# A two-layer graph convolution with residual and layer norm: some gathers moved from GpSimd to single rows on SP

## The chip, the core and the metric

The kernel runs on one core of a Trainium2 chip. The metric is the device time of one execution in microseconds (us); before the change the median of three runs is 1244.72 us (1244.22 to 1245.06). Five engines work side by side, each with its own queue, and meet only at semaphores: TensorE (PE; PEld is its weight load), VectorE (DVE), ScalarE (ACT), GpSimd (POOL) and SyncE (SP), which computes nothing here and issues DMAs. A "q" behind an engine's name (SPq, POOLq) means its queue's own instructions.

## The reference

There are N = 100,000 nodes with 96 features, x, and E = 25,000 edges with 32 features each; the edges are sorted by destination. Two layers of the same form follow one another, and then a residual and a norm:

```
msg = x[src] @ W_msg + edge_attr @ W_edge         # one row for each edge
agg = segment_max(msg, dst)                       # nodes with no edge: 0
c   = leaky_relu(agg + x @ W_root + b)            # slope 0.01
c1  = layer 1 of x;  c2 = layer 2 of c1 (same src, dst, edge_attr)
out = layernorm(x + c2)                           # over the 96 features
```

All is float32.

## The kernel before

**Two sorts of work.** Most nodes have no edge coming in, so their rows need only the products with W_root. The kernel does this dense work for all N rows, in NQ = 98 pairs of blocks of 1024 rows (`load_pair`, `store_pair`, `layer1`, `layer2` and the functions named `dense_...`), and does the edges apart. The edges are padded from 25,000 to 25,088 and cut into NT = 196 tiles of 128, four tiles (TPC) to a chunk, NCH = 49 chunks of 512. The last tile, number 195, holds 40 real edges and 88 of padding. At the end the rows of nodes with edges are scattered over the dense result.

**Three stages.** In stage A, for each chunk, GpSimd gathers the rows x[src] with four indirect DMAs (`gather_src`, one for each tile of 128 rows), TensorE transposes them (`forward`), multiplies with the weights, and VectorE's scan along the sorted edges forms the running maximum for each destination. In stage S the maxima are scattered to a table in DRAM, `agg1_table`, which ScalarE's queue has filled with zeros, 49 chunks of four scatters. In stage B the second layer gathers the first layer's maxima of the sources from this table (`gather_src` again), and rows of x for two ends: the source side keeps its root product from A in DRAM, and for the destinations of the edges (`gather_dst`, with the indices `own_i`) x is gathered to `g_dst`. After B the finished edge rows are scattered to `out`.

**GpSimd's order** is written out by hand: the 49 x 4 gathers of A, with the g_dst gathers of chunks 0 to 6 in between (`EARLY`); 49 x 4 scatters to the table; the g_dst gathers of chunks 7 to 9; a wait until every scatter has landed (`sc_t`); then for each chunk of B four gathers of g_src and, four chunks ahead, four of g_dst; then 49 x 4 scatters to `out`, each chunk of which waits until SP has reported that the dense rows below it are stored (`s_stored`). g_src has RS = 6 buffers of a chunk, so a gather waits until TensorE has transposed the chunk six before it (`a_t`, `b_t`); g_dst has RD = 10.

**SP's order** is one queue: after the constants, in each tick of A (one for each chunk) the loads of edge features and mask, the store of the kept root product (`keep_root`), and the tick's dense steps; 14 of the 98 dense steps lie in A, 35 in the 49 ticks of S, 25 in the 49 of B, the rest behind. A dense step d loads pair d + 2 once buffers are free (lines 339 and 343), stores pair d - 3 once it is normed (354), then waits until pair d - 4 has landed in `out` and adds one to `s_stored` (362). Stage B adds `load_back`, which loads the kept roots.

TensorE's, VectorE's and ScalarE's queues follow the same ticks: the chunk's edge work with the tick's dense steps in between. TensorE and VectorE wait for a chunk of g_dst by its semaphore `l_dst` (64 for four tiles).

Of the kernel before, what the change touches and what calls it, by code (L numbers as in the profile page):

```python
# [4 lines left out]
P = 128  # L5
# [28 lines left out]
NM = 25  # L34
VROWS = 2
AHEAD = 4
LAND = 8
FLIGHT = 3
ZA = 25
# [16 lines left out]
EARLY = {t: (t - 8) // 5 for t in range(8, 8 + 5 * (RD - SEAM), 5)}  # L56


def gnn_kernel(nc, x, xt, src, dst, dst_next, dst_row, dst_prev, aside, eat,
               w1m, w1e, w1r, b1, w2m, w2e, w2r, b2, out):  # L60
    f32 = mybir.dt.float32
    i32 = mybir.dt.int32
# [15 lines left out]
    with ctx:  # L78
# [21 lines left out]

        src_i = sb("src_i", [P, NT], i32)
        own_i = sb("own_i", [P, NT], i32)
        dst_i = sb("dst_i", [P, NT], i32)
        dst_n = sb("dst_n", [P, NT], i32)
        end_i = sb("end_i", [P, NT], i32)
# [44 lines left out]
        s_ident0 = sem("s_ident0")  # L150
        s_ident = sem("s_ident")
        s_epsc = sem("s_epsc")
        s_zero = sem("s_zero")
        s_ones = sem("s_ones")
        s_prep = sem("s_prep")
# [65 lines left out]
        def cols(j):  # L221
            return slice(j * P, (j + 1) * P)
# [1 line left out]
        def row(j):  # L224
            return slice(j * D, (j + 1) * D)

        def slot(landed, k):
            return landed[k * TPC:(k + 1) * TPC]

        def half(h):  # L230
            return slice(h * CH, (h + 1) * CH)
# [10 lines left out]
        @block.gpsimd  # L242
        def _(pool):
            nc.gpsimd.memset(ident[:, :], 0.0).then_inc(s_ident0, 1)
            pool.wait_ge(s_ident0, 1)
            nc.gpsimd.affine_select(out=ident[:, :], in_=ident[:, :], compare_op=ALU.not_equal,
                                    fill=1.0, base=0, pattern=[[-1, P]],
                                    channel_multiplier=1).then_inc(s_ident, 1)

            def gather_src(rows, c, e):  # L250
                for r in range(TPC):
                    t = c * TPC + r
                    if e < RS:
                        pass
                    elif e - RS < NCH:
                        pool.wait_ge(a_t, e - RS + 1)
                    else:
                        pool.wait_ge(b_t, e - RS - NCH + 1)
                    if e >= FLIGHT:
                        pool.wait_ge(l_src[(e - FLIGHT) % RS * TPC + r], 16 * ((e - FLIGHT) // RS + 1))  # L260
                    nc.gpsimd.indirect_dma_start(  # L261
                        out=g_src[:, e % RS, row(r)], out_offset=None, in_=rows,
                        in_offset=bass.IndirectOffsetOnAxis(ap=src_i[:, t:t + 1], axis=0),
                    ).then_inc(l_src[e % RS * TPC + r], 16)

            def gather_dst(c, e):
                for r in range(TPC):
                    t = c * TPC + r
                    if c >= RD:
                        pool.wait_ge(e_u, c - RD + 1)  # L270
                    pool.wait_ge(l_src[(e - FLIGHT + 1) % RS * TPC + r], 16 * ((e - FLIGHT + 1) // RS + 1))
                    nc.gpsimd.indirect_dma_start(  # L272
                        out=g_dst[:, c % RD, row(r)], out_offset=None, in_=x,
                        in_offset=bass.IndirectOffsetOnAxis(ap=own_i[:, t:t + 1], axis=0),
                    ).then_inc(l_dst[c % RD], 16)

            def scatter(rows, c, landed, rows_done):
                for r in range(TPC):
                    t = c * TPC + r
                    pool.wait_ge(rows_done, c + 1)  # L280
                    if t >= LAND:
                        pool.wait_ge(landed[t % LAND], 16 * (t // LAND))
                    nc.gpsimd.indirect_dma_start(  # L283
                        out=rows, out_offset=bass.IndirectOffsetOnAxis(ap=end_i[:, t:t + 1], axis=0),
                        in_=nat[:, t, :], in_offset=None).then_inc(landed[t % LAND], 16)

            pool.wait_ge(s_src, 16)

            for c in range(NCH):
                gather_src(x, c, c)  # L290
                if c in EARLY:
                    pool.wait_ge(s_prep, 12)
                    gather_dst(EARLY[c], c)

            for c in range(NCH):
                last = (c + 1) * TPC - 1
                pool.wait_ge(s_zeroed, nc.gpsimd.value_load(zone_i[P - 1:P, last:last + 1], min_val=1, max_val=NZ))
                pool.sem_inc(s_open, 1)
                pool.wait_ge(s_open, c + 1)
                scatter(table, c, sc_t, a_nc)  # L300
            pool.wait_ge(s_zeroed, NZ)
            for c in range(RD - SEAM, RD):
                gather_dst(c, NCH)
            for k in range(LAND):
                pool.wait_ge(sc_t[k], 16 * ((NT + LAND - 1 - k) // LAND))

            for c in range(NCH):
                gather_src(table[0:N, :], c, NCH + c)
                if RD <= c + AHEAD < NCH:
                    gather_dst(c + AHEAD, NCH + c)  # L310

            for c in range(NCH):
                last = (c + 1) * TPC - 1
                pool.wait_ge(s_stored, nc.gpsimd.value_load(pair_i[P - 1:P, last:last + 1], min_val=1, max_val=NQ))
                pool.sem_inc(s_under, 1)
                pool.wait_ge(s_under, c + 1)
                scatter(out, c, sc_o, e_done)

        @block.sync
        def _(sp):  # L320
# [3 lines left out]
            sp.dma_start(row_d[:, :], dst_row).then_inc(s_index, 16)  # L324
            sp.dma_start(row_p[:, :], dst_prev).then_inc(s_index, 16)
            sp.dma_start(aside_i[:, :], aside).then_inc(s_index, 16)
            for to, of in ((wm1[0:D, :], w1m), (wm1[D:P, :], w1e), (wr1[0:D, :], w1r), (b1c[:, :], b1),
                           (wm2[0:D, :], w2m), (wm2[D:P, :], w2e), (wr2[0:D, :], w2r),
                           (wr1[D:D + 1, :], b1.rearrange("d o -> o d")),
                           (wr2[D:D + 1, :], b2.rearrange("d o -> o d"))):  # L330
                sp.dma_start(to, of).then_inc(s_const, 16)
# [32 lines left out]
            def dense(steps):  # L364
                for d in steps:
                    load_pair(d + 2)
                    store_pair(d - 3)

            def load_edges(c, e, product_done, scan_done):
                k = e % R  # L370
                if c >= R:
                    sp.wait_ge(product_done, c - R + 1)
                    sp.wait_ge(scan_done, c - R + 1)
                sp.dma_start(xe[D:P, k, :], eat[c]).then_inc(l_ea[k], 16)
                sp.dma_start(mask[:, k, :], mask_c[c].to_broadcast([D, CH])).then_inc(l_mask[k], 16)
# [13 lines left out]
            for t in range(NCH):  # L389
                if t + 2 < NCH:  # L390
                    load_edges(t + 2, t + 2, a_r, a_scan)
                if t >= 1:
                    keep_root(t - 1)
                dense(STEPS_A[t])
            keep_root(NCH - 1)
            for t in range(NCH):
                dense(STEPS_S[t])

            def load_back(c):
                if c >= NCH:  # L400
# [13 lines left out]
            for t in range(NCH):  # L414
                load_back(t + 2)
                dense(STEPS_B[t])
            dense(range(LATE, NQ + 3))
            stored(NQ - 1)
            for k in range(YR):
# [5 lines left out]
        def _(pe):  # L425
            pe.wait_ge(s_ident, 1)
            pe.wait_ge(s_const, 9 * 16)
            pe.wait_ge(s_ones, 3)

            def forward(rows, done, landed=(), count=0):  # L430
                for r in range(TPC):
                    if landed:
                        pe.wait_ge(landed[r], count)
                    last = nc.tensor.transpose(ps_t[0:D, cols(r)], rows[:, row(r)], ident[:, :])  # L434
                last.then_inc(done, 1)

            def product(ps, w, t, done):
# [37 lines left out]
            for t in range(NCH):  # L475
                k = t % R
                if t >= 1:
                    pe.wait_ge(a_xe, t)
                forward(g_src[:, t % RS, :], a_t, slot(l_src, t % RS), 16 * (t // RS) + 16)
                dense(STEPS_A[t], 0)  # L480
                if t >= 1:
                    maxima_back(t - 1)
# [27 lines left out]
            for c in range(NCH + 1):  # L510
                e = NCH + c
                k = e % R
                if c < NCH:
                    if c >= 1:
                        pe.wait_ge(b_xd, c)
                    else:
                        pe.wait_ge(a_xe, NCH)
                    forward(g_src[:, e % RS, :], b_t, slot(l_src, e % RS), 16 * (e // RS) + 16)
                    dense(STEPS_B[c], 0)
                else:  # L520
                    dense(STEPS_B[c], 0)
# [2 lines left out]
                    sums_back(c - 1)  # L524
                if c < NCH:
                    pe.wait_ge(l_dst[c % RD], 64 * (c // RD) + 64)
                    pe.wait_ge(b_z1, c + 1)
                    forward(g_dst[:, c % RD, :], b_own)
                    dense(STEPS_B[c], 1)
                    pe.wait_ge(b_c1, c + 1)  # L530
                    pe.wait_ge(l_ea[k], 16 * (e // R) + 16)
# [170 lines left out]
        def _(dve):  # L702
# [3 lines left out]
            V.memset(xtb[D:D + 1, :, :], 1.0).then_inc(s_ones, 1)  # L706
            V.memset(c1t[D:D + 1, :, :], 1.0).then_inc(s_ones, 1)
            V.memset(c1d[D:D + 1, :, :], 1.0).then_inc(s_ones, 1)
            dve.wait_ge(s_index, 5 * 16)
            V.tensor_tensor(row_m[:, :], row_d[:, :], row_p[:, :], ALU.is_equal).then_inc(s_prep, 1)  # L710
            V.tensor_tensor(eq_c[:, :], dst_i[:, :], dst_n[:, :], ALU.is_equal).then_inc(s_prep, 1)
# [144 lines left out]
            def edge_y(c):  # L856
                dve.wait_ge(b_nc, c + 1)
                dve.wait_ge(l_dst[c % RD], 64 * (c // RD) + 64)
                u = ps_n[:, 0:TPC * D]
                V.scalar_tensor_tensor(out=u, in0=u, scalar=SLOPE, in1=g_dst[:, c % RD, :],  # L860
                                       op0=ALU.mult, op1=ALU.add).then_inc(e_u, 1)
# [86 lines left out]
```

## Time and profile before

| | |
|---|---|
| median of three runs | 1244.72 us (1244.22 to 1245.06) |
| the profiled execution | 1244.21 us |
| its span, first to last instruction | 1242.4 us |
| mean granted TensorE clock, as a share of full speed | 0.732 |
| mean DMA rate | 200 GB/s |
| stage A, GpSimd's gathers | 3 to 283 us |
| stage S, GpSimd's scatters to the table | 283 to 531 us |
| stage B, GpSimd's gathers | 546 to 987 us |
| final scatters to `out` | 987 to 1235 us |

Stages are read from the timeline of GpSimd; the other engines come somewhat later. Read the table with the rows below: a busy share is busy time over the span, and idle time of an engine counts only where that engine sets when something ends. In rows, `L261` is line 261 of the kernel, `g_src<-in_x,src_i` says what is written from what, and an arrow `<-` before another engine's name says what ended the idle time or wait.

### The profile page before, as it was taken

The page shows a single profiled execution, that of the slowest core. Times are in us where ns is not written, and L with a number is a line of the kernel's source. Part 1 is how long each engine was busy: PE and PEld are TensorE (multiplying, and loading weights), DVE is VectorE, ACT ScalarE, POOL GpSimd, SP SyncE. Part 2 cuts the span into 40 slices and gives each one's busy share as a digit, 9 for nine tenths or more (in the row PEclk, how much of TensorE's full clock was granted, in tenths as well). Part 3 has the DMA queues.
Part 4 walks back from the last instruction along what each step waited for, and adds up shares of the span by engine and source line. Part 5 has one row for each costly group of instructions (what it writes and reads, how often), then busy time and mean ns, then how long its engine had stood idle before and what let it go on. Part 6 is the DMA issues. An engine that isn't in the chain of part 4 may idle for free.

```text
span 1242.4 us, 17632 instructions
## 1 busy us (share of the span) xinstructions
PE 1025.8 (83%) x4312; PEld 687.0 (55%) x4312; DVE 822.9 (66%) x1879; ACT 691.8 (56%) x1669; POOL 933.9 (75%) x986
## 2 busy tenths in 40 slices
PE   4778687788999999928988989889898898999930
PEld 2344343345666666616666666666665665666620
DVE  4454354557777777719868777777877777777740
ACT  2354354566666666606656566565666667666640
POOL 7777777777777777777777777777777777777775
PEclk9988788898555555559879888887888885555555
DMA  7877778789999777745565655546555536767620
GB/s 208 263 243 228 216 237 262 232 261 346 380 385 380 258 214 209 225 136 143 152 163 125 165 129 160 160 126 165 135 156 146 146 115 190 228 206 216 188 85 32
DMA packets 105949, 248.96 MB, mean 200 GB/s; under 512 B 26640, under 2 KB 27536, under 8 KB 105848
## 3 DMA queue, kind: packets, MB, share of 16 engines
q1 hardware_dynamic: 67432, 161.21, 42.6%
q0 software_dynamic: 31360, 48.23, 15.4%
q10 hardware_dynamic: 7056, 38.40, 8.1%
q8 instruction: 36, 0.59, 0.2%
q14 instruction: 65, 0.53, 0.1%
HBM read 141.94 MB, written 105.80 MB: 199 GB/s over the span
## 4 chain that ended last, share of the span: by engine, by line
PE 36%; DMA 19%; issue 13%; ACT 13%; POOL 13%; DVE 3%; POOLq 1%; DVEq 0%; ACTq 0%; SPq 0%
DMA agg_table<-nat,end_i 10%; DMA g_src<-in_x,src_i 7%; PE ps L448 7%; PE ps_z L458 7%; ACT yo L605 6%; POOL g_src L261 5%; PE ps_m L438 4%; PE ps_n L505 4%; PE ps_n L506 4%; POOL agg_table L283 4%; PE ps_t L434 4%; PE ps_r L542 2%; POOL out L283 2%; ACT nat L672 2%; DMA out<-nat,end_i 2%
## 5 line engine op out<-in xcount | busy, mean ns | idle before, releaser
L458 PEld LDWEIGHTS ps_z<-wr,c1t 97*128 97x128 f32 x1568 | 305.3, 277 | 141.8 <-issue 115.8
L458 PE MATMUL ps_z<-wr,c1t 97*128 97x96 f32 x1568 | 301.7, 359 | 6.0 <-DVE yo L781 5.9
L448 PE MATMUL ps<-xtb,wr 97*96 97x512 f32 x392 | 303.9, 870 | 0.0
L605 ACT ACTIVATE yo<-yo,shift,rstd 128x96 f32<-128x96 f32 x638 | 238.0, 456 | 0.5 <-DVE shift L755 0.5
L283 POOL DMA_INDIRECT out<-nat,end_i x196 | 188.2, 960 | 59.8 <-issue 37.5
L283 POOL DMA_INDIRECT agg_table<-nat,end_i x196 | 188.0, 959 | 59.8 <-issue 51.0
L261 POOL DMA_INDIRECT g_src<-in_x,src_i x196 | 185.3, 946 | 61.0 <-issue 51.2
L261 POOL DMA_INDIRECT g_src<-agg_table,src_i x196 | 186.0, 949 | 59.8 <-issue 52.1
L272 POOL DMA_INDIRECT g_dst<-in_x,own_i x196 | 185.7, 948 | 59.7 <-issue 56.1
L774 DVE TENSOR_TENSOR c1t<-ps,c1t 96x512 f32<-96x512 f32 x196 | 134.4, 686 | 79.4 <-ACT c1t L579 79.3
L739 DVE TENSOR_TENSOR_SCAN mx<-mask,mx,ps_m 96x512 f32<-96x512 f32 x96 | 122.1, 1272 | 85.9 <-PE ps_m L438 85.8
L579 ACT ACTIVATE c1t<-ps 96x512 f32<-96x512 f32 x196 | 115.1, 587 | 87.4 <-PE ps L448 87.2
L438 PE MATMUL ps_m<-xe,wm 128*96 128x512 f32 x196 | 130.9, 757 | 33.4 <-ACT xe L571 26.2
L505 PE MATMUL ps_n<-wr,c1d 97*128 97x96 f32 x392 | 91.2, 321 | 57.9 <-DVE c1d L904 57.9
L766 DVE SCALAR_TENSOR_TENSOR ps_z<-ps_z,xn 128x384 f32<-128x384 f32 x196 | 110.7, 565 | 38.5 <-ACT yo L588 38.0
L588 ACT ACTIVATE yo<-ps_z 128x384 f32<-128x384 f32 x196 | 94.5, 482 | 61.1 <-PE ps_z L458 53.4
L434 PE MATMUL ps_t<-ident,g_src 128*96 128x128 f32 x392 | 69.9, 291 | 65.7 <-DMA g_src<-in_x,src_i 31.1
L505 PEld LDWEIGHTS ps_n<-wr,c1d 97*128 97x128 f32 x392 | 74.5, 230 | 77.5 <-DVE c1d L904 71.8
L792 DVE BATCH_NORM_STATS2 stat<-yo 128x6 f32<-128x192 f32 x392 | 112.7, 350 | 2.5
L434 PEld LDWEIGHTS ps_t<-ident,g_src 128*96 128x96 f32 x392 | 48.8, 133 | 108.9 <-issue 68.9
L781 DVE TENSOR_TENSOR yo<-ps_z,yo 128x384 f32<-128x384 f32 x196 | 106.6, 544 | 0.1
L506 PE MATMUL ps_n<-ident,mx 96*128 96x96 f32 x392 | 92.3, 325 | 0.0
(60 smaller groups left out, 1153.3 us busy)
## 6 DMA issues: line engine op xcount, KB each, us to landing
xtb<-in_xt SPq DMA_DIRECT2D x98, 384.0 KB, 5.7
xn<-in_x SPq DMA_DIRECT2D x97, 384.0 KB, 6.0
out<-yo SPq DMA_DIRECT2D x97, 384.0 KB, 6.5
agg_table<-zero ACTq DMA_DIRECT2D x48, 768.0 KB, 7.0
mask<-mask_row SPq DMA_DIRECT2D x98, 192.0 KB, 4.9
root_keep<-rt SPq DMA_DIRECT2D x49, 192.0 KB, 4.1
rt<-root_keep SPq DMA_DIRECT2D x49, 192.0 KB
xe<-in_eat SPq DMA_DIRECT2D x98, 64.0 KB, 3.5
```

The lines of the kernel that those rows point to most:

```text
L261: nc.gpsimd.indirect_dma_start(out=g_src[:, e % RS, row(r)], out_offset=None, in_=rows, in_offset=bass.IndirectOffsetOnAxis(ap=src_i[:, t: ...
L272: nc.gpsimd.indirect_dma_start(out=g_dst[:, c % RD, row(r)], out_offset=None, in_=x, in_offset=bass.IndirectOffsetOnAxis(ap=own_i[:, t:t + ...
L283: nc.gpsimd.indirect_dma_start(out=rows, out_offset=bass.IndirectOffsetOnAxis(ap=end_i[:, t:t + 1], axis=0), in_=nat[:, t, :], in_offset=N ...
L434: last = nc.tensor.transpose(ps_t[0:D, cols(r)], rows[:, row(r)], ident[:, :])
L438: nc.tensor.matmul(ps[0:D, :], w, t, start=True, stop=True).then_inc(done, 1)
L448: nc.tensor.matmul(ps_1[0:D, h, :], wr1[:, :], xtb[:, k, half(h)], start=True, stop=True).then_inc(d_1, 1)
L458: last = nc.tensor.matmul(ps_z[:, h, row(j)], c1t[:, q % 2, cols(h * HJ + j)], wr2[:, :], start=True, stop=True)
L505: nc.tensor.matmul(ps_n[:, row(r)], c1d[:, c % 2, cols(r)], wr2[:, :], start=True, stop=False)
L506: last = nc.tensor.matmul(ps_n[:, row(r)], mx2[:, c % 2, cols(r)], ident[0:D, 0:D], start=False, stop=True)
L605: last = nc.scalar.activation(yo[:, q % YR, row(j)], yo[:, q % YR, row(j)], ACT.Identity, bias=shift[:, q % 2, j:j + 1], scale=rstd[:, q % ...
L739: V.tensor_tensor_scan(mx[:, c % 2, :], mask[:, mk, :], ps_m[0:D, :], first, ALU.min, ALU.max).then_inc(done, 1)
L774: V.tensor_tensor(t, ps_1[0:D, h, :], t, ALU.max).then_inc(d_c1, 1)
```

## The change

GpSimd leaves out six of its indirect DMAs, and SP moves the rows that they would have moved, each with a DMA of its own of 96 numbers. Tiles 3, 7 and 11 of g_dst (the last tile of chunks 0, 1 and 2: 384 rows, OWN_ROWS) are moved by SP in A (eight rows in every fourth tick) and S (six rows in each tick). Of tile 195 SP moves only the 40 real rows, three times: x[src] in A and table rows in B, eight at a time into a tile of their own, `g_rest`, and x[dst] near the end of B into g_dst. The indices come from a small tensor `src_rest` or from `row_d`, and are loaded to SP's registers up to eight at a time (fewer where a tile, a row of `row_d` or a tick ends). `g_rest` is cleared once by VectorE. The gathers ahead of the tiles left out raise `l_dst` by 32, so that its count stays 64; TensorE and VectorE wait for the new semaphores as well. In the diff, `forward` becomes two functions that do the same transposes.

```
+        def src_landed(e, r):
+            skipped = r == TPC - 1 and e >= NCH - 1 and e % RS == (NCH - 1) % RS
+            return 16 * (e // RS + (0 if skipped else 1))
+        def own_by_rows(t):
+            return t == NT - 1 or (t % TPC == TPC - 1 and t // TPC * P < OWN_ROWS)
...
@@ gather_src
+                    if t == NT - 1:
+                        continue
@@ gather_dst
+                    if own_by_rows(t):
+                        continue
...
-                    ).then_inc(l_dst[c % RD], 16)
+                    ).then_inc(l_dst[c % RD], 32 if own_by_rows(t + 1) else 16)
@@ SP
+            sp.dma_start(src_r[:, :], src_rest).then_inc(s_rest, 16)
...
+            def rows_at(index):
+                return nc.values_load_multi_w_load_instructions(
+                    index, engines=[mybir.EngineType.SP], min_val=0, max_val=N - 1,
+                    skip_runtime_bounds_check_because="sources and destinations of real edges are rows of x")[1]
+            def own_rows(i, end):
+                end = min(end, OWN_ROWS)
+                while i < end:
+                    c, p = i // P, i % P
+                    e = c * CH + (TPC - 1) * P + p
+                    n = min(STEP, end - i, P - p, NT - e % NT)
+                    values = rows_at(row_d[e // NT:e // NT + 1, e % NT:e % NT + n])
+                    for k in range(n):
+                        sp.dma_start(g_dst[p + k:p + k + 1, c, row(TPC - 1)],
+                                     x[bass.ds(values[k], 1), :]).then_inc(r_own, 16)
+                    i += n
+            def rest_rows(i, n, index, rows, where, landed):
+                values = rows_at(index)
+                for k in range(n):
+                    sp.dma_start(where[i + k:i + k + 1, :], rows[bass.ds(values[k], 1), :]).then_inc(landed, 16)
@@ SP, stage A, in tick t behind dense(STEPS_A[t])
+                if t == 0:
+                    sp.wait_ge(s_rest, 16)
+                    sp.wait_ge(s_ones, 4)
+                if t % STEP == 0 and t < REST:
+                    rest_rows(t, STEP, src_r[0:1, t:t + STEP], x, g_rest, r_src)
+                if t % 4 == 3:
+                    own_rows(ROWS_A * (t - 3), ROWS_A * (t + 1))
@@ SP, stage S, behind dense(STEPS_S[t])
+                own_rows(first + ROWS_S * t, first + ROWS_S * (t + 1))
@@ SP, stage B, behind dense(STEPS_B[t])
+                if t == 0:
+                    for k in range(LAND):
+                        sp.wait_ge(sc_t[k], 16 * ((NT + LAND - 1 - k) // LAND))
+                    sp.wait_ge(a_t, NCH)
+                if t % STEP == 0 and t < REST:
+                    rest_rows(t, STEP, src_r[0:1, t:t + STEP], table[0:N, :], g_rest, r_back)
+                if t == NCH - 8:
+                    sp.wait_ge(e_u, NCH - RD)
+                if NCH - 8 <= t < NCH - 8 + REST // STEP:
+                    i = (t - NCH + 8) * STEP
+                    e = (NT - 1) * P + i
+                    rest_rows(i, STEP, row_d[e // NT:e // NT + 1, e % NT:e % NT + STEP], x,
+                              g_dst[:, (NCH - 1) % RD, row(TPC - 1)], r_dst)
@@ TensorE, chunk c of B, ahead of the transposes of g_dst (VectorE the same in edge_y)
+                    if c == 0:
+                        pe.wait_ge(r_own, 16 * OWN_ROWS)
+                    if c == NCH - 1:
+                        pe.wait_ge(r_dst, 16 * REST)
@@ VectorE, at the start
+            V.memset(g_rest[:, :], 0.0).then_inc(s_ones, 1)
```

REST is 40, ROWS_A 2, ROWS_S 6, OWN_ROWS 384, STEP 8.

## Rows read from the trace of the kernel before

**Rows 1.** The page, busy us of each engine (share of span), x instructions.

```profile
PE 1025.8 (83%) x4312; PEld 687.0 (55%) x4312; DVE 822.9 (66%) x1879; ACT 691.8 (56%) x1669; POOL 933.9 (75%) x986
```

**Rows 2.** Groups by line, POOL: count, busy us, mean ns, idle before and releasers.

```profile
L283 POOL DMA_INDIRECT out<-nat,end_i x196 | 188.2, 960 | 59.8 <-issue 37.5 <-DMA out<-nat,end_i 19.8 <-SPq L362 1.2
...
L261 POOL DMA_INDIRECT g_src<-agg_table,src_i x196 | 186.0, 949 | 59.8 <-issue 52.1 <-PE ps_t L434 4.6 <-DMA g_src<-agg_table,src_i 3.0
L272 POOL DMA_INDIRECT g_dst<-in_x,own_i x196 | 185.7, 948 | 59.7 <-issue 56.1 <-DVE ps_n L860 2.7 <-DMA g_src<-in_x,src_i 0.6
L261 POOL DMA_INDIRECT g_src<-in_x,src_i x196 | 185.3, 946 | 61.0 <-issue 51.2 <-PE ps_t L434 4.6 <-DMA g_src<-in_x,src_i 3.7
```

**Rows 3.** Waits of POOL: line waited, releaser, us in total, times, longest us.

```profile
POOL agg_table L283 <- issue: 51.0, 167, 0.4
...
POOL g_src L261 <- PE ps_t L434: 9.2, 30, 0.3
```

**Rows 4.** Timeline of POOL: start us, us long, instruction, idle before it and releaser.

```profile
2.99 1.11 POOL L261 DMA_INDIRECT g_src<-in_x,src_i  x1 [1.51 <-DMA src_i<-in_src]
...
281.76 0.94 POOL L261 DMA_INDIRECT g_src<-in_x,src_i  x1 [0.30 <-issue]
...
529.62 0.95 POOL L283 DMA_INDIRECT agg_table<-nat,end_i  x1 [0.30 <-issue]
...
545.91 0.94 POOL L261 DMA_INDIRECT g_src<-agg_table,src_i  x1 [0.30 <-issue]
...
576.10 0.95 POOL L261 DMA_INDIRECT g_src<-agg_table,src_i  x1 [0.30 <-PE ps_t L434]
...
985.84 0.94 POOL L261 DMA_INDIRECT g_src<-agg_table,src_i  x1 [0.30 <-issue]
...
1230.01 0.96 POOL L283 DMA_INDIRECT out<-nat,end_i  x1 [0.30 <-issue]
...
1233.79 0.95 POOL L283 DMA_INDIRECT out<-nat,end_i  x1 [0.30 <-issue]
```

**Rows 5.** Line 331, two bias rows loaded by SP: issue ns min/median/max.

```profile
L331 SPq DMA_DIRECT2D wr<-in_b x2: 223/276/329, 6.8 to 7.2; - x2
```

**Rows 6.** Line 297, POOL's load of one index to a register: ns min/median/max.

```profile
L297 POOLq TENSOR_LOAD <-zone_i x49: 295/351/1661, 272.4 to 517.6; - x49
L297 POOLq FUSED_REGOPS  x49: 147/147/181, 273.0 to 517.9; - x49
```

**Rows 7.** Waits of SP's queue from 285 to 530 us.

```profile
SPq L343 <- DVE yo L781: 77.6, 22, 4.2
SPq L362 <- DMA out<-yo: 61.6, 18, 6.5
SPq L354 <- DVE yo L802: 15.8, 23, 1.3
SPq L352 <- ACT yo L605: 12.9, 21, 0.6
SPq L380 <- ACT rt L640: 3.3, 2, 3.0
SPq L339 <- PE ps L448: 0.7, 3, 0.3
```

**Rows 8.** Timeline of PE around the start of stage B.

```profile
525.14 1.91 PE L448 MATMUL ps<-xtb,wr 97*96 97x512 f32 x2
548.52 0.42 PE L434 MATMUL ps_t<-ident,g_src 128*96 128x128 f32 x1 [21.47 <-DMA g_src<-agg_table,src_i]
...
552.19 0.45 PE L434 MATMUL ps_t<-ident,g_src 128*96 128x128 f32 x1 [0.84 <-DMA g_src<-agg_table,src_i]
```

**Rows 9.** Line 362, SP's reports of stored pairs: ns, first and last start us.

```profile
L362 SPq EVENT_SEMAPHORE  x98: 17/17/17, 107.5 to 1200.3; - x98
```

**Rows 10.** Waits of ACT from 286 to 410 us.

```profile
ACT yo L588 <- DMA out<-yo: 7.0, 6, 3.0
```

**Rows 11.** Waits of SP's queue from 30 to 285 us.

```profile
SPq L380 <- ACT rt L640: 152.8, 40, 9.1
```

More of the change, by code:

```diff
@@ L36 @@
 AHEAD = 4
+REST = E - (NT - 1) * P
+ROWS_A = 2
+ROWS_S = 6
+OWN_ROWS = 3 * P
+STEP = 8
+assert REST % STEP == 0 and (NT - 1) * P // NT == (E - 1) // NT
 LAND = 8
@@ L56, with gnn_kernel @@
 EARLY = {t: (t - 8) // 5 for t in range(8, 8 + 5 * (RD - SEAM), 5)}
-def gnn_kernel(nc, x, xt, src, dst, dst_next, dst_row, dst_prev, aside, eat,
+def gnn_kernel(nc, x, xt, src, src_rest, dst, dst_next, dst_row, dst_prev, aside, eat,
                w1m, w1e, w1r, b1, w2m, w2e, w2r, b2, out):
@@ L102, in gnn_kernel @@
         own_i = sb("own_i", [P, NT], i32)
+        src_r = sb("src_r", [1, REST], i32)
+        g_rest = sb("g_rest", [P, D])
         dst_i = sb("dst_i", [P, NT], i32)
@@ L152, in gnn_kernel @@
         s_epsc = sem("s_epsc")
+        s_rest = sem("s_rest")
+        r_own = sem("r_own")
+        r_src = sem("r_src")
+        r_back = sem("r_back")
+        r_dst = sem("r_dst")
         s_zero = sem("s_zero")
@@ L225, in row @@
             return slice(j * D, (j + 1) * D)
-        def slot(landed, k):
-            return landed[k * TPC:(k + 1) * TPC]
+        def src_landed(e, r):
[3 more added lines that the diff above has]
+            return t == NT - 1 or (t % TPC == TPC - 1 and t // TPC * P < OWN_ROWS)
         def half(h):
@@ L259, in gather_src @@
                     if e >= FLIGHT:
-                        pool.wait_ge(l_src[(e - FLIGHT) % RS * TPC + r], 16 * ((e - FLIGHT) // RS + 1))
+                        pool.wait_ge(l_src[(e - FLIGHT) % RS * TPC + r], src_landed(e - FLIGHT, r))
                     nc.gpsimd.indirect_dma_start(
@@ L268, in gather_dst @@
                     t = c * TPC + r
+                    if own_by_rows(t):
+                        continue
                     if c >= RD:
                         pool.wait_ge(e_u, c - RD + 1)
-                    pool.wait_ge(l_src[(e - FLIGHT + 1) % RS * TPC + r], 16 * ((e - FLIGHT + 1) // RS + 1))
+                    pool.wait_ge(l_src[(e - FLIGHT + 1) % RS * TPC + r], src_landed(e - FLIGHT + 1, r))
                     nc.gpsimd.indirect_dma_start(
@@ L394, in _ @@
                 dense(STEPS_A[t])
+                if t == 0:
[5 more added lines that the diff above has]
+                    own_rows(ROWS_A * (t - 3), ROWS_A * (t + 1))
             keep_root(NCH - 1)
+            first = ROWS_A * (NCH // 4 * 4)
             for t in range(NCH):
                 dense(STEPS_S[t])
+                own_rows(first + ROWS_S * t, first + ROWS_S * (t + 1))
             def load_back(c):
@@ L427, in _, with forward_src, forward_dst @@
             pe.wait_ge(s_const, 9 * 16)
-            pe.wait_ge(s_ones, 3)
-            def forward(rows, done, landed=(), count=0):
+            pe.wait_ge(s_ones, 4)
+            def forward_src(e, rest, done):
                 for r in range(TPC):
-                    if landed:
-                        pe.wait_ge(landed[r], count)
-                    last = nc.tensor.transpose(ps_t[0:D, cols(r)], rows[:, row(r)], ident[:, :])
+                    if e % NCH == NCH - 1 and r == TPC - 1:
+                        pe.wait_ge(rest, 16 * REST)
+                        rows = g_rest[:, :]
+                    else:
+                        pe.wait_ge(l_src[e % RS * TPC + r], src_landed(e, r))
+                        rows = g_src[:, e % RS, row(r)]
+                    last = nc.tensor.transpose(ps_t[0:D, cols(r)], rows, ident[:, :])
+                last.then_inc(done, 1)
+            def forward_dst(c, done):
+                for r in range(TPC):
+                    last = nc.tensor.transpose(ps_t[0:D, cols(r)], g_dst[:, c % RD, row(r)], ident[:, :])
                 last.then_inc(done, 1)
@@ L478, in _ @@
                     pe.wait_ge(a_xe, t)
-                forward(g_src[:, t % RS, :], a_t, slot(l_src, t % RS), 16 * (t // RS) + 16)
+                forward_src(t, r_src, a_t)
                 dense(STEPS_A[t], 0)
@@ L517, in _ @@
                         pe.wait_ge(a_xe, NCH)
-                    forward(g_src[:, e % RS, :], b_t, slot(l_src, e % RS), 16 * (e // RS) + 16)
+                    forward_src(e, r_back, b_t)
                     dense(STEPS_B[c], 0)
@@ L526, in _ @@
                     pe.wait_ge(l_dst[c % RD], 64 * (c // RD) + 64)
+                    if c == 0:
+                        pe.wait_ge(r_own, 16 * OWN_ROWS)
+                    if c == NCH - 1:
+                        pe.wait_ge(r_dst, 16 * REST)
                     pe.wait_ge(b_z1, c + 1)
-                    forward(g_dst[:, c % RD, :], b_own)
+                    forward_dst(c, b_own)
                     dense(STEPS_B[c], 1)
@@ L858, in edge_y @@
                 dve.wait_ge(l_dst[c % RD], 64 * (c // RD) + 64)
+                if c == 0:
+                    dve.wait_ge(r_own, 16 * OWN_ROWS)
+                if c == NCH - 1:
+                    dve.wait_ge(r_dst, 16 * REST)
                 u = ps_n[:, 0:TPC * D]
@@ L932 @@
     arrays = dict(
-        x=x, xt=xt, src=column(src_p), dst=column(dst_p[1:EP + 1]), dst_next=column(dst_p[2:EP + 2]),
+        x=x, xt=xt, src=column(src_p), src_rest=src_p[(NT - 1) * P:E].reshape(1, REST), dst=column(dst_p[1:EP + 1]), dst_next=column(dst_p[2:EP + 2]),
         dst_row=dst_p[1:EP + 1].reshape(P, NT), dst_prev=dst_p[0:EP].reshape(P, NT),
```

## The prediction

> **What bounds the kernel now.** I read the busy times first, then GpSimd's instructions grouped by line, then the waits of its queue, and last its timeline. The busy times mislead: TensorE stands at 83% and GpSimd (POOL) at 75% [rows 1]. But by line POOL's work is five groups of 196 indirect DMAs, each some 0.95 us long, with about 60 us of idle time in front of each group, put down to "issue" and not to another engine [rows 2]. The waits say the same: once the first indices are there, none before a POOL instruction is longer than 0.4 us, and where TensorE frees a buffer the wait is 0.3 us, as long as the ordinary gap [rows 3]. So POOL does nothing but issue. The timeline gives its pitch: in stage A (gathers of x) 224 DMAs start between 2.99 and 281.76 us, 278.77 / 223 = 1.250 us each; in stage B, 352 DMAs between 545.91 and 985.84 us, 439.93 / 351 = 1.253 us each [rows 4]. 980 DMAs at 1.25 us are 1225 us of the span of 1242.4 us. The chain of waits spreads its shares over many engines, since it changes engine wherever two arrive together; it is no guide here.
>
> The dense work (TensorE, VectorE, ScalarE, and SP, which moves its tiles) runs beside POOL and meets it at two places. Before stage B TensorE ends its last product of stage S at about 527.0 us and sits idle 21.47 us, until the first gather of B has landed at 548.5 us [rows 8]. At the end SP reports the last dense rows as stored at 1200.3 us [rows 9], while POOL starts the last chunk of its final scatter, which needs them, at 1230.01 us [rows 4].
>
> **What is removed.** POOL leaves out six indirect DMAs: three tiles of g_dst (tiles 3, 7 and 11) and the last tile of g_src in stage A, the last tile of g_src and of g_dst in stage B. In A that is 4 x 1.250 = 5.00 us, in B 2 x 1.253 = 2.51 us, together 7.51 us. Each removed slot is a full pitch, as nothing but the DMA's own 0.95 us and the gap of 0.30 us stands in it.
>
> Does the next thing come late? Stage S's scatters start 5 us earlier; no row of them has a wait beyond the ordinary gap. At the start of B the first reuse of a gather buffer is at 576.10 us, and TensorE had emptied it at 552.19 + 0.45 = 552.64 us: 23.5 us of slack [rows 4, 8]. TensorE, which waits for POOL there, comes 5 us earlier as well. At the end the slack is 1230.0 - 1200.3 = 29.7 us; POOL coming 7.5 us earlier leaves 22.2 us even if the dense work gained nothing. So POOL's 7.5 us reach the end.
>
> The gathers whose right neighbour is left out (tiles 2, 6, 10, 194) add 32 to their semaphore instead of 16. No row shows such an increment. A gain has no cause; the cost is between nothing and a whole slot, 4 x 1.25 = 5.0 us. I take nothing, as the number is one operand of an instruction that is issued anyway; both ends stay in the range. The Trainium skill (DMA: Bandwidth & Descriptors, "Why a DMA increments its semaphore by 16 and not by 1") says that for a larger multiple of 16 Pool itself adds the excess; by it the four issues are longer by that write. No run here shows it, and it is a rival below.
>
> **What is added.** SP gets 504 row moves: 40 rows in A, 40 and 40 in B, and 384 destination rows, of which 96 in A and 288 in S; and 78 loads of up to eight indices: 17 in A, 51 in S, 10 in B. All stand in SP's one queue with the dense loads and stores. For a row moved by SP the trace has two cases, of 223 and 329 ns (two bias rows of 384 bytes) [rows 5]. A row address taken from a register needs arithmetic; POOL's one register operation takes 147 ns [rows 6]. Low end 0.223, high end 0.329 + 0.147 = 0.476; I take 0.223 + 0.147 = 0.37 us, as rows follow rows. A load of one index on POOL takes 295 ns at least, 351 in the median, 1661 at most [rows 6]. For up to eight the low end is 0.295; the high end is one after another at the median: 288 / 51 = 5.65 values x 0.351 = 1.98 us in S. I take 1.0 us, between the median and the longest single load.
>
> Only S is tight. There SP's queue waits 77.6 + 61.6 + 15.8 + 12.9 + 3.3 + 0.7 = 171.9 us of some 241 [rows 7]. Added are 288 x 0.37 + 51 x 1.0 = 157.6 us: it fits, barely. Low end 288 x 0.223 + 51 x 0.295 = 79 us; high end 288 x 0.476 + 51 x 1.98 = 238 us, an overrun of 66 us. (All values at the longest load, 1.661 us, would make 615 us; with a median of 0.351 I leave that out.) What hides an overrun: the 21.5 us in which TensorE waits for POOL, and then, since only POOL sets the end, the smaller of the two slacks above, 23.5 - 5.0 = 18.5 us at the buffers (22.2 us at the end). So up to 40 us of delay in S cost nothing: 171.9 + 40 = 212 us of added work. Behind the row moves wait SP's loads of x and xt and stores of y; ScalarE already waits 7.0 us for stores in the first half of S [rows 10], so a small delay shows there first.
>
> The Trainium skill (Runtime: NRT & Kernel Launch, "Instruction fetch mechanics") puts a register load at about 200 ns a register even in bulk, which speaks against eight for the price of one. By it S would hold 288 x (0.37 + 0.2) = 164 us, an estimate that still fits. The trace's single load of 295 ns is above the figure; no run so far loads several.
>
> In A the 136 rows and 17 loads make 136 x 0.37 + 17 = 67 us against 152.8 us in which SP waits there for one row of ScalarE's work alone [rows 11]; the delay of one burst, 8 x 0.37 + 1.0 = 4 us, falls on work that follows POOL. In B 80 rows and ten loads make 40 us in 440. The new wait at B's start (all scatters landed) holds behind it the loads of chunk 3 and of the next dense pair, both for later than the first gathers, for which POOL waits for the same landing. The wait for e_u near the end of B stands behind loads that need later work. The new waits of TensorE and VectorE for r_own come out with SP's end of S. One more load and one memset at the start are under a microsecond, beside POOL's first gathers. Beyond POOL's slots the net is nothing.
>
> **Sum.** The profiled execution took 1244.21 us (span 1242.4): 1244.21 - 7.51 = 1236.7, span 1234.9. The median of the runs, 1244.72, is 0.5 us above the profiled one, so I predict 1237.2 us.
>
> **Rivals.**
> *SP is the bound in S.* The indices come one after another and each row costs its upper price: overrun 66 us, 40 of it hidden, 26 us late: 1237.2 + 26 = 1263 us, slower. It decides from 212 us of added work on (0.74 us for a row with its share of the load), and is slower than before from about 219 us on. For it: SP's issues in S have no row with a register address, and the room is 54 us over my estimate. Against it: the two single rows are short, and a value at 0.351 us with 0.37 for the row makes 208 us, which is still hidden.
> *The increment of 32 takes a slot.* Then 7.5 - 5.0 = 2.5 us are left: 1242.2 us. The skill's sentence above speaks for it; that other POOL instructions beside the DMAs do not widen its 0.30 us gap speaks against.
> *It doesn't do what it says:* the slots left out come back as waits of POOL for what SP now moves: about 1244.7 us. Against it: POOL waits for none of the new semaphores, and the slacks above.
>
> **How the numbers follow.** Forecast 0.72; SP bound in S 0.18; increment 0.06; no effect 0.04. A measurement of this kernel tells no change from about 0.2%, 2.5 us. Faster by more: 0.72, half of the increment case (which lies on the border) and 0.01 of the first rival with a small overrun, 0.76. Within: 0.03 + 0.04 + 0.01 = 0.08. Slower: 0.16. The forecast's own range is 1235 to 1239 us. The whole range goes from 1235 to 1250 us: it takes in the increment, no effect and the milder third of SP's overrun, and leaves out some 0.13.
>
> **What would show it.** Right: POOL has 974 indirect DMAs at a pitch of 1.25 us, S's scatters start near 278 us, B's first gather near 541 us, the last scatter near 1226 us, and no POOL wait over 0.5 us. SP's waits in S shrink to some 15 us, its row moves are 0.2 to 0.35 us, the loads about 1 us. Wrong: TensorE's last product of S ends after about 567 us (SP bound), POOL waits for PE ps_t or for stored rows by microseconds, or tiles 2, 6, 10 and 194 take about 2 us instead of 0.95.

## The result: 1277.9 us, slower by 2.65%

The changed kernel takes 1277.9 us in the median (1274.81 to 1280.69), beside 1244.46 us (1243.93 to 1245.23) for the kernel before on the same chip: a ratio of 1.0265, with a 95% interval of 1.0252 to 1.0277. The prediction was 1237.2 us with a range up to 1250: wrong in the direction. The rival that SP becomes the bound in stage S is the one that happened, at 1278 us and not at its 1263.

The page of the profile after, busy time and the span in 40 slices (tenths busy):

```profile
span 1274.3 us, 19222 instructions
...
PE 1034.8 (81%) x4312; PEld 691.4 (54%) x4312; DVE 822.7 (65%) x1880; ACT 694.4 (54%) x1669; POOL 928.3 (73%) x980
...
PE   4777777788776788885988988988988988999990
POOL 7777777777777777761577777777777777777775
```

POOL does 974 + 6 instructions in place of 986, so the six DMAs are gone. But slices 18 and 19, counted from 0 (573 to 637 us), show a hole in POOL's row that the row before the change did not have. The groups by line put a number on it (instructions, busy us, mean ns, idle before and its releasers), to be read beside [rows 2]:

```profile
L280 POOL DMA_INDIRECT g_src<-agg_table,src_i x195 | 184.6, 947 | 83.0 <-issue 54.8 <-PE ps_t L504 27.0 <-DMA g_src<-agg_table,src_i 1.2
L280 POOL DMA_INDIRECT g_src<-in_x,src_i x195 | 184.3, 945 | 60.7 <-issue 46.7 <-DMA g_src<-in_x,src_i 8.2 <-PE ps_t L504 4.0
L293 POOL DMA_INDIRECT g_dst<-in_x,own_i x192 | 182.4, 950 | 74.3 <-issue 54.9 <-DVE ps_n L944 18.2 <-DMA g_src<-in_x,src_i 1.2
```

POOL's timeline has the places, to be read beside [rows 4]:

```profile
278.00 0.98 POOL L304 DMA_INDIRECT agg_table<-nat,end_i  x1 [0.30 <-issue]
...
540.75 0.94 POOL L280 DMA_INDIRECT g_src<-agg_table,src_i  x1 [0.30 <-issue]
...
569.58 0.94 POOL L280 DMA_INDIRECT g_src<-agg_table,src_i  x1 [0.30 <-issue]
594.45 0.94 POOL L280 DMA_INDIRECT g_src<-agg_table,src_i  x1 [23.92 <-PE ps_t L504]
...
615.23 0.94 POOL L293 DMA_INDIRECT g_dst<-in_x,own_i  x1 [16.08 <-DVE ps_n L944]
...
1265.71 0.95 POOL L304 DMA_INDIRECT out<-nat,end_i  x1 [0.30 <-issue]
```

Up to 569.58 us all goes as predicted: S's scatters start at 278.00 us and B's first gather at 540.75, 5 us earlier than before. Then POOL waits twice, 23.92 us for TensorE to empty the first g_src buffer and 16.08 us for VectorE to release the first g_dst buffer. Less the ordinary 0.30 us each, that is 39.4 us; the six DMAs saved 7.5; 39.4 - 7.5 = 31.9 us, and the span went from 1242.4 to 1274.3 us, by 31.9. These two waits are the whole loss.

TensorE is late because it starts B late. In its timeline, beside [rows 8]:

```profile
587.94 2.02 PE L523 MATMUL ps<-xtb,wr 97*96 97x512 f32 x2 [2.72 <-DMA xtb<-in_xt]
...
593.12 1.06 PE L504 MATMUL ps_t<-ident,g_src 128*96 128x128 f32 x4
```

There is no idle time in front of B's first transposes any more: the dense work of S ends at 593.1 us and not at 527.0, 66 us later, and on its way waits for xtb tiles from SP. ScalarE waits for SP's stores as well: in S 80.0 us in place of 7.0 [rows 10]. SP itself waits for almost nothing from 285 to 545 us, where it waited 171.9 us before (285 to 530 us) [rows 7]; these are all of its waits there (us in total, times, longest):

```profile
SPq L376 <- DVE yo L882: 1.2, 2, 1.0
SPq L365 <- DVE yo L861: 0.9, 3, 0.5
SPq L361 <- PE ps L523: 0.8, 2, 0.6
SPq L384 <- DMA out<-yo: 0.3, 1, 0.3
```

So SP's queue is full from end to end of S. What fills it, by line (ns min/median/max; line 392 is the load of indices, line 404 the move of a destination row):

```profile
L392 SPq TENSOR_LOAD <-row_d x68: 517/1699/4877, 33.0 to 1028.3; - x68
L392 SPq TENSOR_LOAD <-src_r x10: 694/725/2122, 19.7 to 899.2; - x10
...
L404 SPq FUSED_REGOPS  x384: 37/37/42, 34.7 to 595.7; - x192
L404 SPq MOVE g_dst<-in_x x384: 29/29/29, 34.7 to 595.7; - x192
L404 SPq DMA_DIRECT2D g_dst<-in_x x384: 224/228/957, 34.8 to 595.8; - x192
```

A row is cheap and mostly regular: arithmetic of 37 ns, a move of 29, a DMA issue of 228 in the median (957 at most), some 0.41 us from one to the next. Over all 288 rows of S it is 0.47 us in the mean, as some issues last longer. A load is dear and irregular. SP's timeline shows where (only DMA issues are listed, so a load is the gap before a group of rows):

```profile
543.15 0.33 SPq L361 DMA_DIRECT2D xtb<-in_xt  x1
543.53 0.42 SPq L365 DMA_DIRECT2D xn<-in_x  x1
544.06 0.37 SPq L376 DMA_DIRECT2D out<-yo  x1
547.57 2.38 SPq L404 DMA_DIRECT2D g_dst<-in_x  x6
550.00 0.33 SPq L361 DMA_DIRECT2D xtb<-in_xt  x1
```

Between the store's issue, which ends at 544.43 us, and the first row at 547.57 lie 3.1 us, almost all of it one load. Taken one by one, the 40 loads right behind a store last 2.44 us in the median, the 16 behind a row 1.13 us, and the eight in quiet stretches behind a mask load 0.73 us, though those fetch eight values and the others mostly six.

### The profile page after: what moved, and what is told of

Its sections match the earlier page's. It is cut to its first block, busy times and chain, and to the rows that moved or that the text cites. A ratio compares the mean times of both kernels' runs of the same rounds, so it can differ in the third digit from the quotient of the medians.

```text
span 1274.3 us, 19222 instructions
## 1 busy us (share of the span) xinstructions
PE 1034.8 (81%) x4312; PEld 691.4 (54%) x4312; DVE 822.7 (65%) x1880; ACT 694.4 (54%) x1669; POOL 928.3 (73%) x980
## 4 chain that ended last, share of the span: by engine, by line
PE 32%; DMA 18%; SPq 13%; issue 12%; ACT 11%; POOL 8%; DVE 4%; POOLq 1%; ACTq 0%; DVEq 0%
DMA out<-nat,end_i 7%; DMA g_src<-in_x,src_i 7%; SPq L392 5%; POOL out L304 5%; PE ps_m L513 5%; SPq L404 5%; PE ps L523 5%; ACT yo L684 5%; PE ps_n L580 4%; PE ps_z L533 4%; PE ps_n L581 4%; POOL g_src L280 2%; PE ps_t L509 2%; PE ps_r L621 2%; ACT nat L751 2%
## 5 line engine op out<-in xcount | busy, mean ns | idle before, releaser
L523 PE MATMUL ps<-xtb,wr 97*96 97x512 f32 x392 | 307.3, 879 | 54.6 <-DMA xtb<-in_xt 54.4
L293 POOL DMA_INDIRECT g_dst<-in_x,own_i x192 | 182.4, 950 | 74.3 <-issue 54.9
L819 DVE TENSOR_TENSOR_SCAN mx<-mask,mx,ps_m 96x512 f32<-96x512 f32 x96 | 122.1, 1272 | 91.9 <-PE ps_m L513 91.9
L523 PEld LDWEIGHTS ps<-xtb,wr 97*96 97x96 f32 x392 | 70.0, 230 | 60.7 <-DMA xtb<-in_xt 60.0
```

The costliest lines, as they stand in the source:

```text
L293: nc.gpsimd.indirect_dma_start(out=g_dst[:, c % RD, row(r)], out_offset=None, in_=x, in_offset=bass.IndirectOffsetOnAxis(ap=own_i[:, t:t + ...
L523: nc.tensor.matmul(ps_1[0:D, h, :], wr1[:, :], xtb[:, k, half(h)], start=True, stop=True).then_inc(d_1, 1)
L819: V.tensor_tensor_scan(mx[:, c % 2, :], mask[:, mk, :], ps_m[0:D, :], first, ALU.min, ALU.max).then_inc(done, 1)
```

## Experiments

The theory (Q in the texts on record): in S, SP's queue has 172 us to give; rows and loads together take more, the dense loads and stores come late, TensorE enters B late, and POOL loses more at the buffers than it saved. Rivals are named in each.

**Only the last tile by SP.**

```
-OWN_ROWS = 3 * P
+OWN_ROWS = 0        # and without the two waits for r_own
```

> No destination rows by SP (OWN_ROWS 0); only the last tile's 40 rows in three passes. GpSimd leaves out three slots of 1.25 us. Theory Q (SP's queue is full in stage S, by 288 rows at 0.41 us and 51 loads at 2.0 us): nothing is added in S, so the saving of 3.75 us comes through, 1240.7 us. Rival E (GpSimd's saving is lost on the way to the end whatever SP does): 1244.5 us.

Measured: 1241.46 us (1240.5 to 1243.05) beside 1244.87 us, ratio 0.9973 (0.9963 to 0.9983), 3.4 us less. Rival E falls: what POOL leaves out does reach the end. Three slots give 3.75 us by the prediction's price of a slot, and the interval (0.17% to 0.37%, 2.1 to 4.6 us) holds it.

**Rows without loads.**

```
-                    values = rows_at(row_d[e // NT:e // NT + 1, e % NT:e % NT + n])
...
-                                     x[bass.ds(values[k], 1), :]).then_inc(r_own, 16)
+                                     x[256 * (i + k):256 * (i + k) + 1, :]).then_inc(r_own, 16)
```

> All row moves stay, but the 384 destination rows are taken from fixed addresses, so their register loads and address arithmetic are gone (which rows land there is not the reference's). Theory Q: 288 rows x 0.27 us = 78 us in S against 172 us of SP's waits, no delay, 1237 us. Rival R (the many one-row DMAs hold up the dense tiles' transfers in the DMA rings, loads of registers are harmless): as slow as the change, about 1278 us.

Measured: 1236.91 us (1236.65 to 1237.62), ratio 0.9936 (0.9921 to 0.9951). All 504 row moves are there; the 288 of S take 120 us by the trace, not the 78 expected, and still the full 7.5 us arrive. TensorE starts B in time, with an idle gap in front of it again:

```profile
546.43 1.09 PE L503 MATMUL ps_t<-ident,g_src 128*96 128x128 f32 x4 [17.51 <-DMA g_src<-agg_table,src_i]
```

Rival R, that the one-row DMAs hold up the dense transfers, falls.

**Blocks in place of rows.**

```
-                    for k in range(n):
-                        sp.dma_start(g_dst[p + k:p + k + 1, c, row(TPC - 1)],
-                                     x[bass.ds(values[k], 1), :]).then_inc(r_own, 16)
+                    sp.dma_start(g_dst[p:p + n, c, row(TPC - 1)], x[i:i + n, :]).then_inc(r_own, 16 * n)
```

> The register loads stay, but each group of rows is one DMA of a block of x (values of those rows are not the reference's). Theory Q: 51 loads x 2.0 us + 51 blocks x 0.4 us = 122 us in S, below 172, so about 1237 to 1241 us. Rival R: no one-row DMAs, 1237 us. If the loads alone are the bound in S: over 1250 us.

Measured: 1237.57 us (1237.29 to 1238.0), ratio 0.9943. But the trace holds only 15 register loads, all for the last tile and none for the 384 destination rows: the program keeps no load whose value nothing uses. So this run had neither the loads nor the single rows in S, and tells nothing of loads. The run after the next one keeps the loads.

**Loads one tick ahead.**

```
             for t in range(NCH):
                 dense(STEPS_S[t])
-                own_rows(first + ROWS_S * t, first + ROWS_S * (t + 1))
+                own_moves(held)        # rows of this tick, indices loaded a tick ago
+                held = own_loads(first + ROWS_S * (t + 1), first + ROWS_S * (t + 2)) if t + 1 < NCH else []
```

> The same rows and loads as in the change, but in S each tick's indices are loaded one tick ahead, right behind the row moves instead of right behind a store. Theory Q with the finding that a load behind a row takes 0.98 us and one behind a store 2.4 us: the loads fall to some 1.0 us, 51 us, with 118 us of rows 169 us in S, and the time to 1237 to 1248 us. Rival P (a load has its price wherever it stands): no change, 1278 us.

Measured: 1255.07 us (1253.13 to 1255.85), ratio 1.0079 (1.0064 to 1.0095). It lies between the two: 23 us better than the change, 7 to 18 us worse than Q expected. The same 51 loads of S, moved behind the rows, take 73.6 us in place of 110.1; the median of all loads from row_d fell from 1699 ns to 1148:

```profile
L392 SPq TENSOR_LOAD <-row_d x68: 315/1148/3360, 32.5 to 1007.1; - x68
```

So the same loads cost less at another place, and rival P falls. They did not fall to the 1.0 us expected, but to 1.44 us in the mean. The rows took back a part: their 288 issues lasted 0.33 us in the mean in place of 0.28, longest for the 34 that now stand right behind a store (0.49), and the rows of S took 151 us in place of 136. 73.6 + 151 are 224 us, more than the 172, and SP's queue was still full. B starts at 572.29 us.

**Loads with one row each.**

```
-                    for k in range(n):
-                        sp.dma_start(g_dst[p + k:p + k + 1, c, row(TPC - 1)],
-                                     x[bass.ds(values[k], 1), :]).then_inc(r_own, 16)
+                    sp.dma_start(g_dst[p:p + n - 1, c, row(TPC - 1)], x[i:i + n - 1, :]).then_inc(r_own, 16 * (n - 1))
+                    sp.dma_start(g_dst[p + n - 1:p + n, c, row(TPC - 1)],
+                                 x[bass.ds(values[n - 1], 1), :]).then_inc(r_own, 16)
```

> All 78 register loads stay; of each group of destination rows only the last is moved by its index, the others as one block from fixed addresses (so their values are not the reference's). Theory Q: in S 51 loads at 2.0 to 2.4 us and 51 x (0.41 + 0.45) us of moves, 146 to 166 us against 172 us of SP's waits, so a delay of TensorE of at most 20 us and 1237 to 1242 us. If the loads alone are what fills SP: over 1250 us.

Measured: 1236.52 us (1236.3 to 1237.09), ratio 0.9935 (0.992 to 0.995). All 78 loads are in the trace, and as dear as in the change:

```profile
L392 SPq TENSOR_LOAD <-row_d x68: 658/1666/6254, 34.4 to 973.2; - x68
```

Yet nothing is lost. TensorE ends S at 537.73 + 1.91 = 539.64 us, 12.6 us later than before, but still ahead of B's first gather:

```profile
537.73 1.91 PE L523 MATMUL ps<-xtb,wr 97*96 97x512 f32 x2
547.19 0.42 PE L504 MATMUL ps_t<-ident,g_src 128*96 128x128 f32 x1 [7.54 <-DMA g_src<-agg_table,src_i]
```

Loads with few rows fit into S, rows alone fit; only both together do not. That is a queue with a limit, not a transfer or an instruction that does harm by itself.

**g_dst gathered three chunks ahead in place of four.**

```
-AHEAD = 4
+AHEAD = 3
```

> The change with g_dst gathered three chunks ahead in place of four (AHEAD). Theory B (the second wait of GpSimd in stage B, 16 us at the first reuse of a g_dst buffer, is part of the price): that gather stands one chunk of eight slots, 10 us, later in the queue, so 6 to 10 us come back, about 1268 to 1272 us. Rival (what counts is TensorE's late start of B, and the wait moves to the next buffer): about 1278 us.

Measured: 1275.16 us (1269.81 to 1277.88), ratio 1.0251 (1.0235 to 1.0267); the median lies between theory B's 1268 to 1272 us and the rival's 1278, and the times overlap with those of the change, so the times do not decide. The profile of the fastest of them says where the wait went. The wait for VectorE is gone, and POOL waits twice for TensorE:

```profile
591.61 0.94 POOL L280 DMA_INDIRECT g_src<-agg_table,src_i  x1 [21.27 <-PE ps_t L504]
...
607.82 0.94 POOL L280 DMA_INDIRECT g_src<-agg_table,src_i  x1 [11.52 <-PE ps_t L504]
```

The two waits are 32.2 us above the ordinary gaps, 7.2 less than in the change; in this execution B also started 2.8 us earlier (590.27 us). Most of the second wait moved to the next buffer, as the rival said; some 4 us may be a gain, which one profile does not settle.

**The same six tiles, spread and loaded ahead.**

```
-ROWS_A = 2
-ROWS_S = 6
+OWN_A = 192
...
-                if t % 4 == 3:
-                    own_rows(ROWS_A * (t - 3), ROWS_A * (t + 1))
+                if t % 2 == 1:
+                    own_rows(4 * (t - 1), 4 * (t + 1))
...
+            held = []
             for t in range(NCH):
                 dense(STEPS_S[t])
-                own_rows(first + ROWS_S * t, first + ROWS_S * (t + 1))
+                own_moves(held)
+                held = own_loads(OWN_A + 4 * t, OWN_A + 4 * (t + 2)) if t % 2 == 0 else []
```

> The same six tiles, with 192 destination rows in A and 192 in S in place of 96 and 288, eight at a time in every second tick, and in S the indices loaded behind the rows of the tick before. Theory Q: in S 25 loads at some 1.3 us and 192 rows at 0.41 us, 111 us of 172; in A 232 rows and 29 loads, 130 us of 154: no delay, all of the 7.5 us, 1237 to 1239 us. Rival (any row work on SP beside the dense loads costs time): over 1242 us.

Measured: 1236.74 us (1236.69 to 1237.89) beside 1244.99 us, ratio 0.9938 (0.9924 to 0.9952). Every row of the change is moved with its right index, and the whole 7.5 us arrive. POOL's wait for the first g_src buffer of B is an ordinary gap:

```profile
572.16 0.94 POOL L279 DMA_INDIRECT g_src<-agg_table,src_i  x1 [0.30 <-PE ps_t L512]
```

The loads became cheaper too (line 391 is the load of indices here):

```profile
L391 SPq TENSOR_LOAD <-row_d x54: 449/1130/2878, 26.0 to 972.5; - x54
```

That is not because they stand behind rows. In every other tick SP has no rows to move, so 17 of the 25 loads of S stand right behind a store again. There they last 1.28 us in the median, where the 34 at that place in S of the change last 2.51. Here a load's values are used a tick later, and there are half as many loads; which of these, or what else, makes them cheaper no run separates.

**Two more tiles in stage B.** SP also moves the last source tile of chunks 20 and 40 from the table, eight rows in each of 16 ticks ahead of the chunk, into tiles that TensorE transposes from.

```
+BACK = (20, 40)
...
+                for j, c in enumerate(BACK):
+                    i = (t - c + 18) * STEP
+                    if 0 <= i < P:
+                        rest_rows(i, STEP, src_b[0:1, j * P + i:j * P + i + STEP], table[0:N, :],
+                                  g_back[:, j, :], r_tile[j])
```

> As the one before, and SP also moves the last source tile of chunks 20 and 40 in stage B, eight table rows in a tick, into tiles of their own: GpSimd leaves out eight slots. Theory Q: SP waits for hundreds of us in B and a group takes 8 x 0.41 + 0.75 = 4 us of a tick of 9.7 us, so 8 x 1.25 = 10.0 us less, 1234.5 to 1237 us. Rival (SP's lateness in B costs as it did in S): no better than the one before, 1238 us or more.

Measured: 1234.14 us (1233.51 to 1234.71), ratio 0.9915 (0.9901 to 0.9928), the best of all here: 10.9 us below the kernel before, for eight slots of 1.25 us. Its 32 loads in B last 0.78 us in the median; the 16 right behind a store last 1.50, the others 0.72 to 0.79:

```profile
L398 SPq TENSOR_LOAD <-src_b x32: 688/781/1772, 554.8 to 895.2; - x32
```

Put together, what SP was given in S and when TensorE started B (added up from the traces; a move counts from the start of its first instruction to the start of what follows):

| kernel | loads in S, us | moves in S, us | sum | B starts, us |
|---|---|---|---|---|
| spread and ahead | 32 | 99 | 131 | 547.2 |
| loads with one row | 117 | 44 | 161 | 547.2 |
| load ahead | 74 | 151 | 224 | 572.3 |
| the change | 110 | 136 | 246 | 593.1 |

Up to 161 us B starts in time; between 224 and 246 us, 21 us of added work start it 21 us later. The 172 us that SP's queue waited in S lie between. The agreement is no closer than some us: with g_dst three chunks ahead the sum was 251 us and B started at 590.3.

## Why the prediction was wrong, step by step

*The bound and the removal* held. POOL issues from end to end, a slot is 1.25 us, six slots are 7.5 us, and in four kernels that left SP room the six slots gave 7.3 to 8.5 us.

*The increment of 32* costs nothing: the four gathers that carry it (tiles 2, 6, 10 and 194) last 0.94 to 0.95 us like their neighbours, and the next starts 1.25 us later. Tile 2 is the second line here. That rival falls. The Trainium skill (DMA: Bandwidth & Descriptors, "Why a DMA increments its semaphore by 16 and not by 1") says that Pool adds the excess; these four gathers show no price for it.

```profile
49.44 0.94 POOL L293 DMA_INDIRECT g_dst<-in_x,own_i  x1 [0.30 <-issue]
50.69 0.94 POOL L293 DMA_INDIRECT g_dst<-in_x,own_i  x1 [0.30 <-issue]
51.94 0.94 POOL L280 DMA_INDIRECT g_src<-in_x,src_i  x1 [0.30 <-issue]
```

*The price of a row* was taken as 0.37 us and is 0.47 in the mean over S, close to the 0.476 of my high end: 288 rows are 136 and not 107 us, 29 us missed.

*The price of a load* is the step that failed first. I took 1.0 us, from POOL's single loads [rows 6], and had 1.98 as the upper end; the 51 loads of S took 110 us, 2.16 us each, 59 us more than I took. In quiet stretches eight values cost 0.73 us, so it is not the count of values that is dear here. In the change the dear loads are those right behind SP's own three transfers of 384 KB. I read the median of POOL's loads over all of S and did not ask what would be in flight just where SP's loads stand. The Trainium skill (Runtime: NRT & Kernel Launch, "Instruction fetch mechanics") puts a register load at about 200 ns a register, by which eight values would take an estimated 1.6 us. The 0.73 us measured here is less, and the measurement decides.

With the two, 29 and 59 us, SP had 246 us to do in place of 158, and 172 to give: 74 us over. It came to B's first load at 597.66 us and not at 524.49, 73 us later:

```profile
524.49 0.33 SPq L405 DMA_DIRECT2D rt<-root_keep  x1
...
597.66 0.33 SPq L458 DMA_DIRECT2D rt<-root_keep  x1
```

The first line is of the kernel before, the second of the change. TensorE's S ended 66 us later. The rival's condition, more than 212 us, was met.

*What hides an overrun* is the second step that failed. I counted 40 us: 21.5 us in which TensorE waits, and 18.5 us at the g_src buffers. The first part held. The second did not, as I looked at one kind of buffer. B started at 593.12 us in place of the 543.5 us that POOL's 5 us allowed, 49.6 us late, and POOL lost 39.4: only 10.2 us were hidden, where the g_src buffers alone offered 23.5 (the 18.5 plus those 5). In the load-ahead kernel the lateness was 28.8 us and POOL's two waits (3.5 us for TensorE at g_src, 15.8 for VectorE at g_dst) cost 18.7: again some 10 us hidden. The tighter place is g_dst. In the kernel before, its first reuse is at 581.10 us, and VectorE's instruction that frees it ended at 563.99 + 0.55 = 564.54 us, a slack of 16.6 us:

```profile
581.10 0.94 POOL L272 DMA_INDIRECT g_dst<-in_x,own_i  x1 [0.30 <-DVE ps_n L860]
...
563.99 0.55 DVE L860 SCALAR_TENSOR_TENSOR ps_n<-ps_n,g_dst 128x384 f32<-128x384 f32 x1
```

And the way from B's start to that instruction grew, from 16.0 us to 614.40 + 0.55 - 593.12 = 21.8 us, since SP, late itself, brings the first chunk's kept root late. VectorE's timeline of the change has that wait:

```profile
603.78 0.69 DVE L968 TENSOR_TENSOR rt<-ps_t,rt 96x512 f32<-96x512 f32 x1 [6.99 <-DMA rt<-root_keep]
...
614.40 0.55 DVE L944 SCALAR_TENSOR_TENSOR ps_n<-ps_n,g_dst 128x384 f32<-128x384 f32 x1
```

16.6 - 5.8 = 10.8 us, about the 10.2 that were hidden. Of the 40 us that I counted, 21.5 - 5.0 = 16.5 us in front of B and these 10.2 were there, 26.7 in all: of TensorE's 66.1 us, 39.4 were left. The rival's delay of 66 us was met at TensorE; its 1263 us were too few by what it took as hidden. I had weighed the wait for rows of SP at B's start, but not that SP's other loads for B stand behind the last row move of S.

*Stages A and B* held otherwise: SP's main wait in A fell from 152.8 us [rows 11] to 75.4, and no POOL wait grew in A, nor in B beside the two at its start. A smaller step missed: TensorE was to come to B 5 us earlier. In the kernels that left SP room it started B at 544.4 to 547.7 us, 0.9 to 4.1 us earlier, though POOL's first gather came 5 us earlier; no POOL wait came of it.

*The chances.* I gave the right rival 0.18. Its terms were on the page: between my estimate of 158 us and the queue's 172 there were 14 us, with a load whose price I had between 0.3 and 2.0 us, fifty times over, and the 40 us behind them rested on one kind of buffer. A forecast with so little cover against such bounds deserved little more than even chances.

What stays open is why a register load is stretched. Moving the loads of S from behind the store to behind the rows took them from 110 to 74 us, so the place has a part. But right behind a store they lasted 2.51 us in the median in S of the change, 1.28 in S of the spread kernel and 1.50 in B of the last one, so the place alone does not decide. Some row issues are stretched as well. The runs don't tell whether SP's own three transfers, all transfers in flight, the store's reads or something in the loads themselves does it.

## What to carry to other kernels

An idle share of a queue is room only until it is full: add up what is put there in the stage where it stands, with the price that an instruction has at that place, and treat a sum close to the room as undecided: 158 us against 172 was no margin while the price of a load could be 0.3 or 2.0 us. When an in-order queue gets work, list everything that stands behind it at the seam to the next stage, and look at every ring of buffers that the late engine frees; the tightest decides. And work that overflows in one place may be free in another: the same rows spread over A and S, with half the loads in S, and two more tiles in B, turned 2.65% slower into 0.85% faster.

## What the hardware showed that I had not expected

A load of eight values to registers costs less than eight single ones: 0.73 us in quiet stretches on SP, beside 0.295 us at least for one value on POOL [rows 6]. But SP's loads in S, mostly of six values, last up to 4.9 us (6.3 in one experiment) where SP has just issued large transfers. A one-row DMA with its address from a register takes SP 0.41 us where nothing disturbs it, of which the arithmetic and the move are 0.07, and 0.47 in the mean in S. Where SP had room, 504 of them cost the kernel nothing that these times show.
